# Row maxima over two neighbouring PSUM banks, and the last block's tail by token tile

**Profile.** How to read it: one execution, slowest core, us unless ns; L and a number is a source line. 1 busy time by engine, 2 the same in 40 slices (tenths; PEclk the granted TensorE clock), 3 DMA queues, 4 the chain that set the end, 5 groups by cost and what they waited for, 6 DMA issues and landing times.

```text
span 772.1 us, 12316 instructions
## 1 busy us (share of the span) xinstructions
PE 703.3 (91%) x4492; PEld 314.9 (41%) x4492; DVE 600.0 (78%) x1191; ACT 518.9 (67%) x1033; POOL 107.6 (14%) x114
## 2 busy tenths in 40 slices
PE   7999999999999999999999999999999998857950
PEld 4744433333333444443334354434344432345530
DVE  3278899999999888999898899989878974455420
ACT  3545488888888887777888877787766889430200
POOL 0222100000501000003010000301000301253560
PEclk9999799999999999999999999999999999988995
DMA  6775581030401101010211010103000631593235
GB/s 162 212 141 180 124 111 29 1 92 2 138 24 35 31 0 30 1 30 2 71 45 29 2 29 2 29 4 111 6 25 2 200 129 34 188 309 99 39 31 112
DMA packets 42808, 54.86 MB, mean 71 GB/s; under 512 B 7098, under 2 KB 33739, under 8 KB 42364
## 3 DMA queue, kind: packets, MB, share of 16 engines
q1 hardware_dynamic: 39084, 47.97, 22.8%
q0 software_dynamic: 2576, 5.25, 3.6%
q10 hardware_dynamic: 1088, 0.85, 0.5%
HBM read 35.36 MB, written 18.24 MB: 69 GB/s over the span
## 4 chain that ended last, share of the span: by engine, by line
PE 75%; DVE 10%; ACT 5%; DMA 4%; issue 2%; POOL 1%; SPq 0%; POOLq 0%
PE ps_v L1486 23%; PE ps_a L1382 17%; PE ps_s L1501 15%; DVE cmax L1079 4%; PE ps_s L1334 4%; PE ps_a L1430 3%; PE ps_a L1425 3%; PE ps_s L1637 2%; ACT region L973 2%; PE ps_s L1357 1%; PE ps_a L1396 1%; PE ps_s L1322 1%; DVE cand_space L1225 1%; DMA ctx_sb<-in_ctx_t 1%; PE ps_a L1436 1%
## 5 line engine op out<-in xcount | busy, mean ns | idle before, releaser
L1079 DVE TENSOR_REDUCE cmax<-ps_a 128x1 f32<-128x512 f32 x768 | 483.1, 684 | 60.3 <-PE ps_a L1382 56.0
L973 ACT ACTIVATE region<-ps_s 128x512 f32<-128x512 f32 (+1 forms) x543 | 289.1, 601 | 75.4 <-PE ps_s L1501 74.1
L1501 PE MATMUL ps_s<-rows 50*128 50x512 f32 (+1 forms) x807 | 287.2, 445 | 7.0 <-ACT region L973 4.2
L1382 PE MATMUL ps_a<-rows 48*128 48x512 f32 x768 | 272.7, 449 | 2.8 <-DVE cmax L1079 1.9
L1382 PEld LDWEIGHTS ps_a<-rows 48*128 48x128 f32 x768 | 124.2, 187 | 131.4 <-DVE cmax L1079 107.8
L1501 PEld LDWEIGHTS ps_s<-rows 50*128 50x128 f32 (+1 forms) x807 | 127.6, 182 | 120.2 <-ACT region L973 76.2
L973 ACT ACTIVATE split_own<-ps_s 128x512 f32<-128x512 f32 (+1 forms) x264 | 142.5, 601 | 34.2 <-PE ps_s L1501 33.8
L1486 PE MATMUL ps_v<-region 128*17 128x512 f32 (+1 forms) x1112 | 147.2, 601 | 2.0 <-ACT region L973 2.0
L1486 PE MATMUL ps_v<-split_own,region 128*17 128x512 f32 (+1 forms) x552 | 72.7, 598 | 1.0 <-ACT split_own L973 1.0
L778 POOL TENSOR_SCALAR std<-moments 128x4 f32<-128x4 f32 x3 | 0.7, 231 | 279.0 <-DVE moments L1023 279.0
L1322 PE MATMUL ps_s<-zeros 128*128 128x256 f32 x96 | 26.2, 437 | 12.4 <-DVE finalists L1225 10.6
(11 more groups left out here) (165 smaller groups left out, 501.3 us busy)
## 6 DMA issues: line engine op xcount, KB each, us to landing
region<-in_ew SPq DMA_DIRECT2D x10, 1024.0 KB, 11.0
rows<-q_scr SPq DMA_DIRECT2D x32, 128.0 KB, 2.8
rows<-k_scr SPq DMA_DIRECT2D x6, 400.5 KB, 12.7
rows<-q_scr SPq DMA_DIRECT2D x32, 64.0 KB, 2.9
odd_sum<-zeros SPq DMA_DIRECT2D x1, 2048.0 KB, 8.0
out<-x SPq DMA_DIRECT2D x4, 512.0 KB, 6.3
out<-odd_sum POOLq DMA_DIRECT2D x1, 2048.0 KB, 13.1
att_raw<-pv_raw SPq DMA_DIRECT2D x60, 32.0 KB, 2.0
```

The source lines that it names most:

```text
L973: act.activation(probs(s, kt)[0:keys, h, :], score_bank(s, j)[0:keys, :], ACT.Exp, scale=SCALE).then_inc(exp_done, 1)
L1079: dve.reduce_max(into[:, h % 2, h // 2, t, c:c + 1], bank, AX.X).then_inc(a_free, 1)
L1382: pe.matmul(ps_a[:, A_BANK[i], :], scores_of(q_rows[s.g][rows, h // 2, t * 128:(t + 1) * 128]), scores_of(k_rows[s.g][rows, h // 2, c * 51 ...
L1501: pe.matmul(score_bank(s, j)[0:keys, :], scores_of(k_rows[s.g][rows, h // 2, kt * 128:kt * 128 + keys]), scores_of(q_rows[s.g][rows, h // ...
```

**Timings so far.**

- measured time, median (lowest to highest): 778.15 us (774.82 to 781.66)
- the profiled execution: its time, its span: 774.02 us, 772.1 us
- busy over the span: TensorE, VectorE, ScalarE: 703.3, 600.0, 518.9 us
- 130 to 220 us (first block): TensorE, VectorE, ScalarE: 88.00, 85.84, 73.92 of 90.00 us
- 220 to 600 us (with units): TensorE, VectorE, ScalarE: 371.55, 337.20, 297.44 of 380.00 us
- granted clock in both stretches: 1.00

**Reference program.**

```python
q = layernorm(x) @ Wq + bq            # 2048 x 256, 16 heads of 16
k, v = ctx @ Wk + bk, ctx @ Wv + bv   # 1601 x 256
attn = softmax(q @ k.T / 4)           # per head: 2048 x 1601
x = x + tanh(g_xattn) * (relu((attn @ v) @ W1 + b1) @ W2 + b2)
n = layernorm(x)
probs = softmax(n @ Wg + bg, axis=tokens)
vals, idx = top_k(probs.T, 64)        # per expert
out = mlp3(n[idx]) * vals             # three layers, per expert
x = x + tanh(g_ffn) * zeros.at[idx].add(out)
```

**Patch.** In the steps VectorE reduces two neighbouring banks with one instruction, and the four banks become two pairs. Pairs of chunks and units take the two pairs of banks strictly in turn; a unit takes a whole pair. TensorE issues chunks two and two, both of the first pair ahead of the unit. In the tail each token tile of the last block has a bank of its own for w2, and its sum, LayerNorm, transposes and logits run by tile; the keep-awake matmuls in between go.

```diff
 ORDER = spare_bank_order()
-ARING, AFTER_UNIT = 4, 3
+ARING = 4
 
 
 def row_max_ring():
@@ -150,31 +150,29 @@
     ahead = AHEAD
     bank, before, last = {}, {}, {}
     for c in range(ahead):
-        bank[c], before[c] = c % (ARING - 1), last.get(c % (ARING - 1))
+        bank[c], before[c] = c % (ARING - 1), [last[c % (ARING - 1)]] if c >= ARING - 1 else []
         last[bank[c]] = c
-    turn, back = [ARING - 1] + [(ahead + i) % (ARING - 1) for i in range(ARING - 1)], []
     last[ARING - 1] = ("neg", 0)
     bank[("neg", 0)] = ARING - 1
 
     def take(user):
-        turn.extend(b for b, left in back if left == 0)
-        back[:] = [(b, left - 1) for b, left in back if left]
-        b = turn.pop(0)
-        bank[user], before[user], last[b] = b, last[b], user
-        if isinstance(user, int):
-            turn.append(b)
-        else:
-            back.append((b, AFTER_UNIT))
-
+        slot = len(taken) % 2
+        bank[user], before[user], slots[slot] = 2 * slot, slots[slot], [user]
+        taken.append(user)
+
+    slots, taken = [[last[0], last[1]], [last[2], last[3]]], []
     for n in range(STEPS):
         for kt in range(KT):
-            for i in range(TILE_CHUNKS):
-                for at, name in plan(n):
-                    if at == kt and i == (2 if name == "neg" else 1):
-                        take((name, n + 1 if name == "neg" else n // NG - 1))
-                if ahead < STEPS * ACH:
-                    take(ahead)
-                    ahead += 1
+            if ahead < STEPS * ACH:
+                take(ahead)
+                bank[ahead + 1] = bank[ahead] + 1
+            for at, name in plan(n):
+                if at == kt:
+                    take((name, n + 1 if name == "neg" else n // NG - 1))
+            if ahead < STEPS * ACH:
+                take(ahead + 2)
+                bank[ahead + 3] = bank[ahead + 2] + 1
+                ahead += 4
...
             def store_x2(b):
-                wait(sp, spare_free, b.use("w2_1" if b.n0 == STEPS - 1 else PIECES[-1]) + 1)
+                if b.n0 == STEPS - 1:
+                    sp.wait_ge(sum_done, QT)
+                else:
+                    wait(sp, spare_free, b.use(PIECES[-1]) + 1)
...
+            def copy_rows(t):
+
+                act.wait_ge(rows_turned, t + 1)
+                act.activation(xn2_t[:, :, t * 128:(t + 1) * 128],
+                               turn_banks[t % 2][:, 0:2 * 128].rearrange("p (k n) -> p k n", k=2),
+                               ACT.Copy).then_inc(rows_copied, 1)
+
+            def copy_finalists(t):
+
+                act.wait_ge(logit_filled, t + 1)
+                rows, at = slice(t // 2 * SECOND, t // 2 * SECOND + EX), TOP + t % 2 * 128
+                act.activation(finalists[rows, at:at + 128], logit_bank[32 * t:32 * t + EX, 0:128],
+                               ACT.Identity, bias=bg_sb[rows, :]).then_inc(last_logits, 1)
+
+            def deviation(t):
+
+                act.wait_ge(ln_mean, (NB - 1) * QT + NB * QT + t + 1)
+                act.activation(std[:, t:t + 1], moments[:, t, 1:2], ACT.Sqrt, bias=eps[:, :]).then_inc(ln_std, 1)
+
+            for t in range(QT - 1):
+                deviation(t)
+            copy_rows(0)
+            copy_rows(1)
+            deviation(QT - 1)
+            copy_finalists(0)
+            copy_finalists(1)
+            copy_rows(2)
+            copy_rows(3)
+            copy_finalists(2)
+            copy_finalists(3)
+            for t in range(QT):
+                at = last.block(scale=QB) + t * 128
+                act.activation(logits[:, at:at + 128], logit_bank[32 * t:32 * t + EX, 0:128], ACT.Identity,
+                               bias=bg_sb[0:EX, :]).then_inc(logits_copied, 1)
...
                 bank = ps_a[:, A_BANK[i], :]
-                if h < HG:
+                if h < HG and i >= AHEAD:
+                    dve.wait_ge(a_filled, i + 2)
+                    dve.reduce_max(into[:, :, h // 2, t, c], ps_a[:, A_BANK[i]:A_BANK[i] + 2, :],
+                                   AX.X).then_inc(a_free, 2)
+                elif h < HG:
                     dve.reduce_max(into[:, h % 2, h // 2, t, c:c + 1], bank, AX.X).then_inc(a_free, 1)
                 else:
                     dve.reduce_max(into[:, h - HG, :, t - 1:t + 1, WIDE].rearrange("p a t -> p t a"),
                                    bank[:, 0:2 * PG * REST].rearrange("p (t a n) -> p t a n", t=2, a=PG),
                                    AX.X).then_inc(a_free, 1)
-                if g_local == ACH - 1:
+                if h >= HG and i >= AHEAD and i % 2 == 0:
+                    row_max(i + 1)
+                if g_local == ACH - 1 or g_local == ACH - 2 and i >= AHEAD and h < HG:
                     neg_max(s)
...
             def step(s):
                 chunks = row_max_chunks(s.n0)
                 for kt in range(KT):
-                    for i in range(TILE_CHUNKS):
-                        if i == TILE_CHUNKS - 1:
-                            between(s, kt)
-                        if kt * TILE_CHUNKS + i < len(chunks):
-                            row_max(chunks[kt * TILE_CHUNKS + i])
-                        if kt == NEG_AT and s.n0 < STEPS - 1 and i >= 2:
-                            neg_to_parts(s.after(1), i - 2)
+                    if kt * TILE_CHUNKS < len(chunks):
+                        row_max(chunks[kt * TILE_CHUNKS])
+                    between(s, kt)
+                    if kt == NEG_AT and s.n0 < STEPS - 1:
+                        for j in range(2):
+                            neg_to_parts(s.after(1), j)
+                    if kt * TILE_CHUNKS < len(chunks):
+                        row_max(chunks[kt * TILE_CHUNKS + 2])
...
+            def last_sum(t):
+
+                before = (NB - 1) * QT + NB * QT + t
+                if t == 0:
+                    dve.wait_ge(x2_free, 16 * (NB - 1) + 1)
+                    dve.wait_ge(ln_out, before)
+                    dve.wait_ge(x_biased, T // 128)
+                dve.wait_ge(w2_filled, t + 1)
+                dve.scalar_tensor_tensor(out=x2[:, t, :], in0=tail_banks[t][:, 0:D], scalar=gate[:, 0:1],
+                                         in1=x_in[:, (NB - 1) * QT + t, :], op0=ALU.mult, op1=ALU.add
+                                         ).then_inc(sum_done, 1)
+                dve.wait_ge(sum_done, t + 1)
+                dve.bn_stats(stats[:, t, :], x2[:, t, :]).then_inc(ln_stat, 1)
+                dve.wait_ge(ln_stat, before + 1)
+                dve.bn_aggr(moments[:, t, :], stats[:, t, :]).then_inc(ln_mean, 1)
+
+            def last_norm(t):
+
+                if t == 0:
+                    dve.wait_ge(xn2_free, 16 * (NB - 1) + 1)
+                dve.wait_ge(ln_std, t + 1)
+                dve.reciprocal(rstd[:, t:t + 1], std[:, t:t + 1]).then_inc(ln_rstd, 1)
+                dve.wait_ge(ln_rstd, 2 * NB - 1 + t + 1)
+                dve.tensor_scalar(xn2[:, t, :], x2[:, t, :], moments[:, t, 0:1], rstd[:, t:t + 1],
+                                  ALU.subtract, ALU.mult).then_inc(ln_out, 1)
+
+            last_sum(0)
+            last_norm(0)
+            last_sum(1)
+            last_sum(2)
+            last_norm(1)
+            last_sum(3)
+            last_norm(2)
+            last_norm(3)
+            dve.wait_ge(last_logits, QT)
...
             def bank_turn(user):
 
-                before = A_BEFORE[user]
-                if isinstance(before, int):
-                    pe.wait_ge(a_free, before + 1)
-                elif before is not None and before[0] == "neg":
-                    pe.wait_ge(neg_free, before[1] + 1)
-                elif before is not None:
-                    pe.wait_ge(spare_free, ORDER[before] + 1)
+                for before in A_BEFORE[user]:
+                    if isinstance(before, int):
+                        pe.wait_ge(a_free, (before if before < AHEAD else before + 1) + 1)
+                    elif before[0] == "neg":
+                        pe.wait_ge(neg_free, before[1] + 1)
+                    else:
+                        pe.wait_ge(spare_free, ORDER[before] + 1)
...
                     names = [name for at, name in plan(s.n0) if at == kt]
                     score(s, kt, 0)
                     score(s, kt, 1)
-                    next_chunks(1)
+                    next_chunks(2)
                     if names and names != ["neg"]:
                         for name in names:
                             unit(s, name)
-                        next_chunks(1)
                         score(s, kt, 2)
                         score(s, kt, 3)
-                        next_chunks(1)
                         values_before(kt)
-                        next_chunks(1)
                     elif kt % 2 == 0:
-                        next_chunks(1)
                         score(s, kt, 2)
                         values_before(kt)
                         if names:
                             transpose_neg(s.after(1))
```

(87 more changed lines are left out.)

**After the run.** Slower: a run takes 9.7% more time than it did.

The changed kernel took 850.76 us (848.8 to 854.16) beside 776.72 us for the kernel before (median of four runs): 1.0965 times, interval 1.092 to 1.1011. The profiled execution has a span of 846.6 us against 772.1.

What follows compares the result with a forecast made beforehand. The prediction held TensorE and VectorE nearly matched in the steps, with VectorE binding where there are no units. From 778 us, +54 for waits at units, -12 for merged reductions and -4 for the tail gave about 815 us, range 785 to 832.

Steps and rivals of the forecast that it cites:

- The direction: Whole kernel: slower by over 1% at chance 0.82, within 1% at 0.07, faster by over 1% at 0.11.
- the main mechanism: At 57 units in three blocks: TensorE stalls until the pair filled just after the values is reduced; 0.95 us each, +54 us.
- both of its sides: At a unit: its banks come free 1.8 us after the values' end; TensorE's other work is done at about 0.95 us.
- VectorE binds: About 90 key tiles far from units: VectorE needs 2.58 us against TensorE's 2.2, so cheaper merged reductions give -12 us.
- The tail, -4 us: After the steps: keep-awake matmuls (4.32 us) leave the path and token tiles overlap, -4 us.

**Why the prediction was wrong.**

The direction and the main mechanism were right, the size was not: about 815 us was forecast, at most 832, and it became 850.76.

**Main cause: units wait for the pair of banks filled just ahead of them.** Forecast: 57 units, 0.95 us each, +54 us. Measured: with only the reduction of those pairs shortened to 2x64 of their 2x512 columns, the kernel took 802.35 us instead of 850.76, so the wait is worth 48 us of the 74. The trace has TensorE standing 45.0 us longer in the steps, 44.8 us of recorded waits at units, up to 1.0 us each. This term held, though both of its sides came later than estimated: in the timeline the unit started 2.15 us after the values' end, not 1.8, and TensorE had run out of other work 1.20 us after it, not 0.95.

**The step that failed: "VectorE binds" in steps without units, -12 us.** The forecast set TensorE's need there at 2.2 us per key tile against VectorE's 2.58, and so took most of a shorter reduction for gain. The merged reduction is as cheap as estimated, 1.18 us in a row for two banks instead of 1.29, and VectorE's busy time in such a step fell from 31.76 to 30.17 us. Yet the step grew from 33.49 to 34.86 us. With each merged reduction split into two again it took 34.96 us, so in the changed order the saved VectorE time buys next to nothing there. VectorE's high busy share was taken for a bound, though TensorE was busier in the same step, 32.65 of 33.49 us or 2.51 per key tile. Nor did TensorE wait for VectorE: in the kernel before, the recorded waits of its 512-key chunks for VectorE come to 1.0 us in all between 130 and 745 us. What it did wait for in such a step, within its busy time, is ScalarE: in one of every two key tiles two scores take 0.98 us until ScalarE has emptied their banks, and that stretch took 3.07 us with single reductions and 3.08 with merged ones. Merging also saves little as such: each added element took (1221 - 684)/512 = 1.05 ns, so only the fixed part of one instruction is spared. This agrees with the Trainium skill, "VectorE: DVE Perf Modes", section "The perf-mode tier table (the rule you actually need)": a tensor reduction runs in the plain mode whatever its operand.

**A term left out: the third chunk goes behind the values, about +22 us.** The prediction counted what TensorE has to do while a unit waits, but not that its order had changed in tiles without a wait. With the awaited reductions shortened, TensorE still counted 545.89 us busy in the steps against 524.08 before, for the same matmuls. The same move made alone in the kernel before, with its four single banks, gave the same busy time per step (33.93 us without units, 38.86 with six, where the changed kernel has 33.89 and 38.63) and cost 51 us in all (825.37 against 774.70 us); VectorE then waits longer for work, 86.8 us in the steps against 40.9, and has a queue behind the values. Where it goes shows in the key tiles of a step without units. Behind the values the third chunk falls into the short stretch up to the next values, which grew from 1.89 to 2.10 us in the changed kernel and to 2.11 in the kernel before with that chunk moved; six times 0.21 is 1.3 of the 1.4 us. The long stretch, which the chunk left, gained nothing (3.07 or 3.08 us in all three), as its scores wait for ScalarE anyway. In tiles with a unit the second chunk moved too, ahead of the unit; no run moved it alone, but the equal busy times leave little for it. The shares do not add up strictly; the busy time of the changed kernel rose by 28.5 us, of which the lower clock is part.

**Another left out: the granted clock.** The trace of the changed kernel shows its lower level inside the steps, which the kernel before never had between 130 and 600 us. The busy view of three stretches of the changed kernel, the clock third from the end:

```profile
264.00:272.00 8.00, 6.94 (x35) 2.22 (x33) 4.37 (x5) 4.38 (x9) 0.00 (x0) 0.79 0.02 4
320.00:328.00 8.00, 7.56 (x46) 3.94 (x46) 4.11 (x6) 3.82 (x9) 0.00 (x0) 0.79 0.26 66
...
576.00:584.00 8.00, 8.00 (x38) 3.50 (x37) 4.98 (x7) 4.69 (x9) 0.00 (x0) 0.51 0.23 67
```

A mean of 0.51 is the level of 1.2 GHz for nearly all of that stretch, 1.00 is 2.4 GHz. These stretches lie among units at which TensorE had stood for up to 1 us. Two steps with the same six w2 units, one with such a fall and one without, took 45.96 and 44.42 us, with the same waits at the units (4.9 us): 1.5 us for one fall. With the awaited reductions shortened, no stretch of the steps between 130 and 600 us was below 1.00, so this loss is part of the 48 us. The first step also ended 5.7 us later than before, with the lower level lasting from about 84 to 102 us instead of to 94; that share is read off the trace, and no run isolates it.

**The tail, -4 us, was about right.** Alone in the kernel before it gave 772.45 us against 775.28, with an interval that reaches no change; in the changed kernel's trace the stretch from the last w1 eviction to the first top-k maximum fell from 16.33 to 12.36 us.

**What to carry to other kernels.**

A ring of PSUM banks is also a schedule: when banks are handed out in pairs, look at who needs a bank next and how long before that it was filled; here handing them out two and two cost an in-order engine up to 1.0 us at a unit, with the reductions merged (850.76 us) or split again (854.89 us). Before merging work on a busy engine, check by splitting or shrinking it whether that engine sets the length at all. And moving one chunk behind the values cost 51 us by itself, as much as the wait one is looking at, so price the new order in the tiles where nothing waits.

**What was not expected of the hardware.**

- A TensorE that counts as busy can hide waits: two scores took 0.98 us where ScalarE had yet to empty their banks and 0.49 us right behind a unit, and in a step with six w1 units the busy time went from 38.63 to 41.43 us with the same 247 recorded matmuls.
- Standing still cost more than its length: one fall of the granted clock, right behind a wait of 0.95 us, added 1.5 us to a step of 44.42 us.
- Holding a pair of banks half filled through the values (0.98 us) took the whole kernel from 850.76 to 904.09 us, with a mean granted clock of 0.906 in place of 0.955 in the profiled executions; how much of it is the clock, no run shows.
